# Attention maxima read bank by bank instead of a key row at a time

## The chip, the cores and the metric

The kernel runs on one core of a Trainium2 chip. The metric is the device time of one launch in microseconds (us), the median of three runs. The five engines of a core run their own instruction streams and meet only at semaphores: TensorE (PE, its weight loads are shown as PEld), VectorE (DVE), ScalarE (ACT), GpSimd (POOL) and SyncE (SP).

## The reference, cut to what matters

A transformer layer on x of shape (4, 1024, 128), float32:

```
xn = layernorm(x)
c_q = xn @ W_DQ + b_DQ ; c_kv = xn @ W_DKV + b_DKV
q = [c_q @ W_UQ + b_UQ , c_q @ W_QR + b_QR]      per head, 8 heads
k = [c_kv @ W_UK + b_UK, xn @ W_KR + b_KR]
attn = softmax(q k^T / sqrt(160), over the 1024 keys)
o = (attn @ v) @ W_O + b_O
moe = top-2 of 8 experts, gelu(xn w1 + b1) w2 + b2, weighted
out = x + o + moe
```

The softmax needs, for each of the 4 x 8 x 1024 queries, the maximum of its 1024 scores. The weights are folded, so that a score is one product over 64 latent rows; the kernel carries each number as a rounded high part and a low remainder. The maxima are taken from the high parts of the scores.

## The kernel before, in words

Attention is cut into 16 blocks (`NBLOCKS`), each of one batch, 512 queries and 4 heads. A block has 16 units (`BLOCK`), so there are 256 (`UNITS`). The main loop on every engine goes over slots u = 0 to 255, and slot u does two different things:

- the scores, exponentials and context of unit u: `scores(u, 0)` and `scores(u, 1)` on TensorE (L1145, two matmuls each), `exponentials(u)` on ScalarE (L625), and in every even slot `add_context(u - 1)` (L1163: 4 heads, eight matmul records);
- the maxima of a later unit m = u + 22 (`LEAD` = 22): `maxima(m)` on TensorE (L1182) writes 128 queries x 1024 keys of high-part scores into `mx`, two banks of PSUM, with one matmul of 512 columns each, and VectorE reduces the 1024 columns to one column of `mcol` (L985 to L987).

`mx` is there once. So `maxima(m)` first waits for `max_done` of the unit before (L1191), and the reduction waits for `max_ready` (L985). Units m = 0 to 21 (m < `LEAD`) come in slots u = -22 to -1, a prologue in which every second one may use another place, `sc[1]` (`early_max`). Their waits count in the same semaphores.

The order of instructions on each engine is written out by hand. In an odd slot TensorE has scores(u, 0), the maxima, scores(u, 1), then what `aux_in_slot` names (`fill`: a query projection, a bias, sums, an output, or nothing in slot 9 of a block and where the named thing doesn't exist). In an even slot it has both scores, the maxima, a fill in slot 10 only (and slot 8 of the first block), then the context. VectorE has in each slot the reduction of m, then `read_aux(u - 1)` (for a query: `query_low`, L943) and in some slots more: `route` steps (the choice of experts) in slots 0 to 2 and 9 to 19, `invert_sums` in slot 10 ahead of the reduction.

In slot 10 of a block, after its maxima, `transpose_max` (L1091) waits for the 16 maxima of the next block and transposes their 16 columns of `mcol`; `max_rows` (L948) negates them, and SP moves them into a row of `q_l1` for the scores of the next block. Between slot 127 and 128 (`EXPERTS_AT`) the experts run (`experts`, L1252): they use `mx` and `aux` too, and wait for the last reduction (L1255). After slot 233 no maxima are left.

Of the kernel before, what the change touches and what calls it, by code (L numbers as in the profile page):

```python
# [10 lines left out]
AX = mybir.AxisListType  # L11

P = 128
# [112 lines left out]
def moe_transformer_layer(nc, x, up, weights, wo, consts, w1, w2, out):  # L126
    with ExitStack() as ctx:
        def sb(name, shape, dt=FP32):
            return ctx.enter_context(nc.sbuf_tensor(name, shape, dt))

        def sem(name):
            return ctx.enter_context(nc.semaphore(name))
# [21 lines left out]
        q_l1 = sb("q_l1", [P, RING, QC], FP32R)  # L154
        mcol = sb("mcol", [P, 2, BLOCK])
        mrow = sb("mrow", [BLOCK, P], FP32R)
# [132 lines left out]
        max_ready = sem("max_ready")  # L289
        max_done = sem("max_done")  # L290
        maxT_ready = sem("maxT_ready")
        max_moved = sem("max_moved")
# [135 lines left out]
        def _(pool):  # L428
# [8 lines left out]
            pool.memset(uq3[:, :], 0.0).then_inc(prep_zeroed, 1)  # L437
            pool.wait_ge(prep_zeroed, 1)
            pool.memset(k_h1[KD:P, :].bitcast(FP32), 1.0).then_inc(ones_set, 1)
            pool.wait_ge(ones_set, 1)  # L440
# [236 lines left out]
        def _(dve):  # L677
# [299 lines left out]
            def slot(u):  # L977
                b, s = u // BLOCK, u % BLOCK
                if u == 0:
                    route(0)  # L980
                if b > 0 and s == 10:
                    invert_sums(b - 1)
                m = u + LEAD
                if m < UNITS:
                    dve.wait_ge(max_ready, m + 1)  # L985
                    dve.reduce_max(mcol[:, m // BLOCK % 2, m % BLOCK:m % BLOCK + 1],  # L986
                                   sc[1] if early_max(m) else mx, AX.X).then_inc(max_done, 1)  # L987
                if u != EXPERTS_AT:
                    read_aux(u - 1)
                use = aux_in_slot(u)  # L990
                if use and use[0] == "max":
                    max_rows(use[1])
                if u < 0:
                    beside(u + LEAD)
                if 0 <= u < 3:
                    route(u + 1)
                if 9 <= u < 20:
                    route(u - 5)

            dve.wait_ge(rstd_ready, 2)  # L1000
            normalise(2)
# [26 lines left out]
        def _(pe):  # L1028
# [62 lines left out]
            def transpose_max(b):  # L1091
                pe.wait_ge(max_done, (b + 1) * BLOCK)
                pe.transpose(aux[0:BLOCK, 0:P], mcol[:, b % 2, :], ident).then_inc(maxT_ready, 1)

# [50 lines left out]
            def scores(u, i):  # L1145
# [6 lines left out]
                if u == 1:  # L1152
                    pe.wait_ge(max_done, LEAD)
                if u >= 2:
# [8 lines left out]
            def add_context(u):  # L1163
# [5 lines left out]
                if b == NBLOCKS - 1 and kt == added(b):  # L1169
                    pe.wait_ge(max_done, UNITS)  # L1170
                for h in range(GROUP):
# [10 lines left out]
            def maxima(m):  # L1182
# [6 lines left out]
                earlier = [n for n in range(m) if early_max(n) == early_max(m)]  # L1189
                if earlier:  # L1190
                    pe.wait_ge(max_done, earlier[-1] + 1)  # L1191
                place = sc[1] if early_max(m) else mx
                at, q, tile = block_of(b)[0] * S, ring(b, h), slice(t * P, (t + 1) * P)
                for c in range(NC):
                    last = pe.matmul(place[:, c * QC:(c + 1) * QC], q_hh[:, q, tile],  # L1195
                                     k_lh[:, at + c * QC:at + (c + 1) * QC], start=True, stop=True)
                last.then_inc(max_ready, 1)

# [53 lines left out]
            def experts():  # L1252

                add_context(EXPERTS_AT - 1)
                pe.wait_ge(max_done, EXPERTS_AT + LEAD)  # L1255
                slots_in(0)
# [122 lines left out]
```

## Time and profile before

| | |
|---|---|
| median of 3 runs | 842.82 us (841.72 to 843.68) |
| profiled execution, its own time | 841.18 us |
| span from first to last instruction | 839.4 us |
| mean granted TensorE clock | 0.984 of 2.4 GHz |
| busy: PE, PEld, DVE, ACT, POOL | 95%, 58%, 65%, 48%, 70% |

The span is 1.8 us shorter than the execution's own time: what lies around it is not in the trace. Stages by the span: preparation and prologue to about 80 us; slots 0 to 127 to about 393 us; the experts to about 545 us; slots 128 to 255 to the end. Rows of the timeline read: start, length, engine, line, operation, output<-input, count, and in brackets how long the engine was idle before and what released it. Matmuls overlap each other in such rows, since each record holds the whole way through the array: the pace is the distance between starts. For two merged matmuls (x2) the second start is the merged length minus the length of one.

### The profile page before, as it was taken

To read this page: it belongs to the slowest core of one execution; us is meant where nothing else is said; L and a number is where in the kernel's file an instruction comes from. 1 tells how busy PE (TensorE), PEld (TensorE's weight loads), DVE (VectorE), ACT (ScalarE), POOL (GpSimd) and SP (SyncE) were. 2 spreads that over 40 slices of the span, in tenths; PEclk is the share of its full clock that TensorE was granted. 3 is DMA by queue.
4 is the path that set the end of the run, shared out by engine and by line. 5 is a ranking of instruction groups with operands and counts; after the bars stand their busy time and mean duration, and the time that the engine had idled before them with its cause. 6 is when DMAs were issued, how large, how long until landed. Compare 5 with 4: busy or idle time off the path is not lost.

```text
span 839.4 us, 12468 instructions
## 1 busy us (share of the span) xinstructions
PE 793.7 (95%) x4284; PEld 488.3 (58%) x4284; DVE 541.7 (65%) x881; ACT 404.1 (48%) x606; POOL 587.6 (70%) x361
## 2 busy tenths in 40 slices
PE   6787879999999999999999999999999999999996
PEld 5554434555555555554889989855555555555543
DVE  5889687656565565655778877766566666656303
ACT  3452434555455555554434434445555555554552
POOL 2470553979999999994354555578879797796980
PEclk9897999999999999999999999999999999999999
DMA  9930000111111111113677777522202121000120
GB/s 249 182 101 2 1 1 7 40 43 46 43 52 53 43 49 40 49 30 105 166 205 216 214 212 215 161 39 58 39 5 40 27 40 27 14 6 10 40 62 28
DMA packets 62966, 62.10 MB, mean 74 GB/s; under 512 B 10551, under 2 KB 47287, under 8 KB 62871
## 3 DMA queue, kind: packets, MB, share of 16 engines
q1 hardware_dynamic: 48504, 43.54, 20.5%
q0 software_dynamic: 5696, 13.58, 6.3%
q10 hardware_dynamic: 8704, 4.20, 1.8%
q8 instruction: 35, 0.57, 0.3%
q14 instruction: 27, 0.22, 0.1%
HBM read 41.89 MB, written 18.88 MB: 72 GB/s over the span
## 4 chain that ended last, share of the span: by engine, by line
PE 82%; DVE 9%; DMA 4%; ACT 2%; issue 2%; SPq 1%; DVEq 0%; ACTq 0%
PE ps L1158 16%; PE ps L1172 15%; PE ps L1195 14%; PE ps L1159 13%; PE ps L1240 5%; PE ps L1118 5%; PE ps L1230 4%; DVE mcol L986 3%; DMA w_t<-w 2%; PE ps L1082 2%; PE ps L1125 1%; ACT probs L637 1%; PE ps L1050 1%; DMA xg<-x_sorted 1%; PE ps L1221 1%
## 5 line engine op out<-in xcount | busy, mean ns | idle before, releaser
L986 DVE TENSOR_REDUCE mcol<-ps 128x1 f32<-128x1024 f32 x256 | 313.0, 1224 | 200.8 <-PE ps L1195 200.3
L637 ACT ACTIVATE probs<-ps 128x1024 f32<-128x1024 f32 x256 | 260.1, 1024 | 266.8 <-PE ps L1159 263.7
L472 POOL TENSOR_TENSOR psum<-psum,probs 128x1024 f32<-128x1024 f32 x134 | 318.4, 2444 | 3.1 <-ACT probs L637 2.1
L1158 PE MATMUL ps<-q_hh,k_lh 128*128 128x512 f32 x512 | 220.3, 430 | 0.0
L1159 PE MATMUL ps<-q_l,k_h 67*128 67x512 f32 x512 | 204.6, 400 | 0.0
L1195 PE MATMUL ps<-k_lh,q_hh 128*128 128x512 f32 x512 | 170.7, 416 | 21.1 <-DVE mcol L986 17.2
L1158 PEld LDWEIGHTS ps<-q_hh,k_lh 128*128 128x128 f32 x512 | 97.4, 190 | 134.6 <-ACT probs L637 104.0
L472 POOL TENSOR_TENSOR psum<-probs 128x1024 f32<-128x1024 f32 x32 | 77.9, 2446 | 101.2 <-PE ps L1118 64.2
L1172 PE MATMUL ps<-probs,ckv 128*32 128x512 f32 x1024 | 136.4, 605 | 2.4 <-ACT probs L637 2.4
L497 POOL DMA_INDIRECT y_of_tokens<-y_out,dst_of x78 | 75.5, 968 | 85.0 <-DVE y_out L930 73.2
L1195 PEld LDWEIGHTS ps<-k_lh,q_hh 128*128 128x128 f32 x512 | 84.8, 195 | 70.6 <-issue 61.6
L1159 PEld LDWEIGHTS ps<-q_l,k_h 67*128 67x128 f32 x512 | 97.9, 191 | 15.7
L590 ACT ACTIVATE h_t<-ps,w_t 128x256 f32<-128x256 f32 x156 | 61.1, 475 | 83.6 <-PE ps L1230 81.4
L1240 PE MATMUL ps<-h_t,w_t 128*128 128x256 f32 x312 | 73.8, 380 | 0.0
L488 POOL DMA_INDIRECT x_sorted<-stage,slot_of x64 | 63.0, 984 | 12.8 <-issue 6.7
L1230 PE MATMUL ps<-xgT,w_hl 128*128 128x256 f32 x468 | 68.2, 295 | 0.7 <-DVE xgT L903 0.4
L1230 PEld LDWEIGHTS ps<-xgT,w_hl 128*128 128x128 f32 x468 | 60.4, 190 | 6.1 <-issue 4.5
L1240 PEld LDWEIGHTS ps<-h_t,w_t 128*128 128x128 f32 x312 | 56.3, 191 | 5.9
L1172 PEld LDWEIGHTS ps<-probs,ckv 128*32 128x32 f32 x1024 | 20.2, 108 | 48.7 <-issue 42.1
L595 ACT ACTIVATE q_hh<-ps 128x512 fp32r<-128x512 f32 x64 | 37.8, 591 | 12.1 <-PE ps L1082 12.0
L945 DVE TENSOR_TENSOR q_l<-ps,q_hh 64x512 fp32r<-64x512 f32 x64 | 43.0, 672 | 0.8 <-ACT q_hh L595 0.8
L451 POOL TENSOR_SCALAR xn<-acc,mv,rstd 128x128 f32<-128x128 f32 x20 | 15.7, 800 | 29.1 <-DVE rstd L709 29.1
(146 smaller groups left out, 577.4 us busy)
## 6 DMA issues: line engine op xcount, KB each, us to landing
w_t<-w SPq DMA_DIRECT2D x39, 258.5 KB, 2.8
w_t<-w SPq DMA_DIRECT2D x39, 256.0 KB, 3.1
x_sorted<-zero_row SPq DMA_DIRECT2D x1, 5070.0 KB, 33.3
xg<-x_sorted SPq DMA_DIRECT2D x39, 130.0 KB, 2.6
stage<-x_normalised ACTq DMA_DIRECT2D x32, 128.0 KB, 2.1
acc<-y_of_tokens POOLq DMA_DIRECT2D x8, 512.0 KB, 5.8
packed_w<-reciprocals SPq DMA_DIRECT2D x15, 256.0 KB
acc<-x SPq DMA_DIRECT2D x4, 512.0 KB, 7.0
```

Source lines behind the costliest of these rows:

```text
L472: pool.tensor_tensor(psum[:, pair, :], before, probs[:, u % PROBS, :], ALU.add).then_inc(pool_added, 1)
L488: pool.indirect_dma_start(out=xs_dram, out_offset=bass.IndirectOffsetOnAxis(ap=slot_of[:, k, t:t + 1], axis=0), in_=stage[:, t % STAGED, k ...
L497: pool.indirect_dma_start(out=y_dram, out_offset=bass.IndirectOffsetOnAxis(ap=dst_of[:, i % 4, a:a + 1], axis=0), in_=y_out[:, i % 4, a, : ...
L590: act.activation(h_t[:, i % 2, f * SLOTS:(f + 1) * SLOTS], ps[:, f * 512:f * 512 + SLOTS], ACT.Gelu, bias=w2_t[:, i % 3, FT * D + f:FT * D ...
L637: act.activation(probs[:, u % PROBS, :], sc[u % 2], ACT.Exp, scale=SCALE).then_inc(probs_ready, 1)
L986: dve.reduce_max(mcol[:, m // BLOCK % 2, m % BLOCK:m % BLOCK + 1], sc[1] if early_max(m) else mx, AX.X).then_inc(max_done, 1)
L1158: pe.matmul(sc[u % 2][:, here], k_lh[:, at:at + P], q_hh[:, q, :], start=True, stop=False)
L1159: last = pe.matmul(sc[u % 2][:, here], k_h1[0:QS, at:at + P], q_l1[0:QS, q, :], start=False, stop=True)
L1172: last = pe.matmul(cx[h * DC:(h + 1) * DC, :], ckv[:, block_of(b)[0] * KT + kt, :], probs[:, (u - 1 + h // 2) % PROBS, h % 2 * QC:(h % 2 + ...
L1195: last = pe.matmul(place[:, c * QC:(c + 1) * QC], q_hh[:, q, tile], k_lh[:, at + c * QC:at + (c + 1) * QC], start=True, stop=True)
L1230: last = pe.matmul(ps[:, f * 512:f * 512 + SLOTS], w1_hl[:, i % 2, w, f * P:(f + 1) * P], xgT[:, i % 2, v, :], start=(w == v), stop=(w == 1))
L1240: last = pe.matmul(mx[:, 512:512 + SLOTS], w2_t[:, i % 3, f * P:(f + 1) * P], h_t[:, i % 2, f * SLOTS:(f + 1) * SLOTS], start=(f == 0), st ...
```

## The change

Each of the two banks of `mx` gets its own signal both ways, for m >= `LEAD`. `maxima(m)` waits for bank c of the unit before just ahead of matmul c, and each of the two matmuls increments `max_ready` (before: one wait for both, one increment after both). VectorE takes two reductions of 512 columns, each behind its own wait and with its own increment of `max_done`, into two neighbouring columns of `mcol`, which now has a last axis of 2. For m < `LEAD` there is still one wait, one reduction and one increment, by 2; it fills the first of the two columns, and the second keeps a value of -3e38, which GpSimd writes once at the start (`lowest_set`, with a wait on GpSimd and one on VectorE). After the 16th unit of a block VectorE waits for its own `max_done` and joins the pairs with a third kind of reduction, 128 x 16 x 2 into `mbest`, and signals `max_joined`; `transpose_max` waits for that and reads `mbest`. All other waits on `max_done` count twice as far.

```diff
-        mcol = sb("mcol", [P, 2, BLOCK])
+        mcol = sb("mcol", [P, 2, BLOCK, NC])
+        mbest = sb("mbest", [P, BLOCK])
...
             pool.wait_ge(prep_zeroed, 1)
+            pool.memset(mcol[:, :, :, :], -3.0e38).then_inc(lowest_set, 1)
+            pool.wait_ge(lowest_set, 1)
             pool.memset(k_h1[KD:P, :].bitcast(FP32), 1.0).then_inc(ones_set, 1)
...
                 if m < UNITS:
-                    dve.wait_ge(max_ready, m + 1)
-                    dve.reduce_max(mcol[:, m // BLOCK % 2, m % BLOCK:m % BLOCK + 1],
-                                   sc[1] if early_max(m) else mx, AX.X).then_inc(max_done, 1)
+                    into = mcol[:, m // BLOCK % 2, m % BLOCK, :]
+                    if m < LEAD:
+                        dve.wait_ge(max_ready, NC * (m + 1))
+                        dve.reduce_max(into[:, 0:1], sc[1] if early_max(m) else mx, AX.X).then_inc(max_done, NC)
+                    else:
+                        for c in range(NC):
+                            dve.wait_ge(max_ready, NC * m + c + 1)
+                            dve.reduce_max(into[:, c:c + 1], mx[:, c * QC:(c + 1) * QC], AX.X).then_inc(max_done, 1)
+                    if m % BLOCK == BLOCK - 1:
+                        dve.wait_ge(max_done, NC * (m + 1))
+                        dve.reduce_max(mbest[:, :], mcol[:, m // BLOCK % 2, :, :], AX.X).then_inc(max_joined, 1)
...
+            dve.wait_ge(lowest_set, 1)
...
             def transpose_max(b):
-                pe.wait_ge(max_done, (b + 1) * BLOCK)
-                pe.transpose(aux[0:BLOCK, 0:P], mcol[:, b % 2, :], ident).then_inc(maxT_ready, 1)
+                pe.wait_ge(max_joined, b + 1)
+                pe.transpose(aux[0:BLOCK, 0:P], mbest[:, :], ident).then_inc(maxT_ready, 1)
...
                 earlier = [n for n in range(m) if early_max(n) == early_max(m)]
-                if earlier:
-                    pe.wait_ge(max_done, earlier[-1] + 1)
...
                 for c in range(NC):
+                    if earlier and (c == 0 or m >= LEAD):
+                        n = earlier[-1]
+                        pe.wait_ge(max_done, NC * n + (c + 1 if n >= LEAD else NC))
                     last = pe.matmul(place[:, c * QC:(c + 1) * QC], q_hh[:, q, tile],
                                      k_lh[:, at + c * QC:at + (c + 1) * QC], start=True, stop=True)
-                last.then_inc(max_ready, 1)
+                    if m >= LEAD:
+                        last.then_inc(max_ready, 1)
+                if m < LEAD:
+                    last.then_inc(max_ready, NC)
```

## Rows read from the trace of the kernel before

**Rows 1.** The page: span, shares of the engines, and the group of the reductions.
```profile
span 839.4 us, 12468 instructions
...
PE 793.7 (95%) x4284; PEld 488.3 (58%) x4284; DVE 541.7 (65%) x881; ACT 404.1 (48%) x606; POOL 587.6 (70%) x361
...
L986 DVE TENSOR_REDUCE mcol<-ps 128x1 f32<-128x1024 f32 x256 | 313.0, 1224 | 200.8 <-PE ps L1195 200.3
```

**Rows 2.** Busy time by stretch: from:to length, PE, PEld, DVE, ACT, POOL (count), clock, DMA.
```profile
84.00:92.00 8.00, 4.61 (x21) 2.27 (x21) 7.76 (x12) 2.43 (x3) 2.42 (x1) 1.00 0.00 0
...
116.00:124.00 8.00, 4.64 (x21) 2.19 (x21) 7.71 (x13) 3.21 (x5) 2.67 (x2) 1.00 0.00 1
...
140.00:390.00 250.00, 249.94 (x1316) 135.99 (x1313) 152.70 (x155) 131.98 (x185) 229.78 (x137) 1.00 0.16 48
```

**Rows 3.** The waits over the whole span: in total, times, longest.
```profile
PE ps L1195 <- DVE mcol L986: 17.2, 17, 2.5
```

**Rows 4.** Timeline, slots 1 and 2 of block 3, with a query between.
```profile
206.17 0.40 PE L1159 MATMUL ps<-q_l,k_h 67*128 67x512 f32 x1
...
206.41 0.63 PE L1195 MATMUL ps<-k_lh,q_hh 128*128 128x512 f32 x2
...
207.08 1.23 DVE L986 TENSOR_REDUCE mcol<-ps 128x1 f32<-128x1024 f32 x1 [0.32 <-PE ps L1195]
...
207.35 0.39 PE L1082 MATMUL ps<-xq,wq_abs 128*128 128x512 f32 x1
...
207.58 0.40 PE L1158 MATMUL ps<-q_hh,k_lh 128*128 128x512 f32 x1
...
208.28 0.40 PE L1159 MATMUL ps<-q_l,k_h 67*128 67x512 f32 x1
...
208.52 0.64 PE L1195 MATMUL ps<-k_lh,q_hh 128*128 128x512 f32 x2
...
209.09 1.07 PE L1172 MATMUL ps<-probs,ckv 128*32 128x512 f32 x8
```

**Rows 5.** Timeline, slots 3 and 4 of block 8, with nothing between.
```profile
552.28 0.63 PE L1195 MATMUL ps<-k_lh,q_hh 128*128 128x512 f32 x2
...
552.95 1.22 DVE L986 TENSOR_REDUCE mcol<-ps 128x1 f32<-128x1024 f32 x1 [0.32 <-PE ps L1195]
...
553.92 0.39 PE L1159 MATMUL ps<-q_l,k_h 67*128 67x512 f32 x1
...
554.32 0.70 PE L1195 MATMUL ps<-k_lh,q_hh 128*128 128x512 f32 x2
554.96 1.06 PE L1172 MATMUL ps<-probs,ckv 128*32 128x512 f32 x8
```

**Rows 6.** Timeline of PEld alone: first and last load of L1195 after 0.40 idle.
```profile
153.95 0.30 PEld L1195 LDWEIGHTS ps<-k_lh,q_hh 128*128 128x128 f32 x2 [0.41 <-issue]
...
782.07 0.30 PEld L1195 LDWEIGHTS ps<-k_lh,q_hh 128*128 128x128 f32 x2 [0.41 <-issue]
```

**Rows 7.** Timeline, the maxima and the transpose of slot 10, block 3.
```profile
228.12 0.71 PE L1195 MATMUL ps<-k_lh,q_hh 128*128 128x512 f32 x2
...
228.67 0.27 PE L1093 MATMUL ps<-packed_w,mcol 128*16 128x128 f32 x1
```

**Rows 8.** Groups of DVE by shape, and one row of the timeline with three reductions.
```profile
L822 DVE TENSOR_REDUCE ctxn<-w_t 128x32 f32<-128x256 f32 x2 | 0.8, 420 | 0.1
...
L709 DVE TENSOR_TENSOR rstd<-rstd 128x8 f32<-128x8 f32 x4 | 0.7, 168 | 0.1
...
76.66 3.47 DVE L986 TENSOR_REDUCE mcol<-ps 128x1 f32<-128x1024 f32 x3
```

**Rows 9.** Timeline, TensorE released by VectorE: prologue, slot 3, slot 129.
```profile
72.00 0.37 PE L1093 MATMUL ps<-packed_w,mcol 128*16 128x128 f32 x1 [1.01 <-DVE mcol L986]
...
92.24 1.02 PE L1195 MATMUL ps<-k_lh,q_hh 128*128 128x512 f32 x2 [2.53 <-DVE mcol L986]
...
547.96 0.71 PE L1195 MATMUL ps<-k_lh,q_hh 128*128 128x512 f32 x2 [0.95 <-DVE mcol L986]
```

More of the change, by code:

```diff
@@ L290, in moe_transformer_layer @@
         max_done = sem("max_done")
+        max_joined = sem("max_joined")
+        lowest_set = sem("lowest_set")
         maxT_ready = sem("maxT_ready")
@@ L1152, in scores @@
                 if u == 1:
-                    pe.wait_ge(max_done, LEAD)
+                    pe.wait_ge(max_done, NC * LEAD)
                 if u >= 2:
@@ L1169, in add_context @@
                 if b == NBLOCKS - 1 and kt == added(b):
-                    pe.wait_ge(max_done, UNITS)
+                    pe.wait_ge(max_done, NC * UNITS)
                 for h in range(GROUP):
@@ L1254, in experts @@
                 add_context(EXPERTS_AT - 1)
-                pe.wait_ge(max_done, EXPERTS_AT + LEAD)
+                pe.wait_ge(max_done, NC * (EXPERTS_AT + LEAD))
                 slots_in(0)
```

## The prediction

> **What bounds the kernel now.** I read the page first. TensorE is busy for 95% of the span, VectorE for 65% [rows 1], so a change that adds VectorE time and takes away TensorE waits looks good on average; but an average mixes stages. The view by stretch separates them. From 140 to 390 us TensorE is busy for 249.9 of 250 us and VectorE for 153 [rows 2]: there the kernel is bound by TensorE. In 84 to 92 and 116 to 124 us VectorE is busy for 7.8 and 7.7 of 8 us and TensorE for 4.6 [rows 2]: in these stretches (the routing steps) VectorE is the bound, and time added to it counts.
>
> The view of waits says what the edited wait costs: TensorE waited 17.2 us for the maxima's reduction, 17 times [rows 3]. By that row nothing is left to gain in the long stages, since most of the sum lies in the prologue and the routing. I did not trust it, since a matmul's record holds the way through the array and hides a short gap. So I read starts. With a query between, the starts are 207.35, 207.58 and, three further on, 208.28: 0.233 us per matmul of 512 columns. The maxima follow at 208.52 (0.24) and the context at 209.09: 0.81 us from the last score matmul to the context [rows 4]. Where nothing lies between the odd and the even slot, the last score matmul starts at 553.92, the maxima at 554.32, the context at 554.96: 1.04 us [rows 5]. The reduction before had ended at 552.95 + 1.22 = 554.17, 0.15 before the maxima start. This is a wait for VectorE that the waits don't list: 0.17 us ahead of the first maxima matmul and 0.06 ahead of the second. In the timeline of weight loads it shows as 0.40 us of idle instead of 0.15 to 0.19. From 140 us on there are 16 of these, the first at 153.95 and the last at 782.07 [rows 6]: slot 10 of blocks 1 to 13, and three other slots without a fill.
>
> **The price of the parts, step by step.**
>
> The two reductions. No row has a reduction of 512 columns. One of 1024 takes 1.224 us [rows 1], one of 256 takes 0.420 [rows 8], so 1.047 ns per column and 0.69 us for 512. Three in a row take 3.47 us, so each starts 1.12 us after the one before, 0.10 before that one's recorded end [rows 8]. Two halves thus end 0.59 + 0.69 = 1.28 us after the first begins: +0.05 us per unit. The bounds are 0 (half of 1.224 each) and +0.15 (no overlap). I take 0.05, because the three reductions show the overlap on the same tiles.
>
> The trace shows an overlap of 0.10 us per reduction [rows 8]. The Trainium skill ("VectorE: DVE Perf Modes", section "The DRAIN you can't avoid") says that the next operation does not start until the pipe is empty, and so to keep the number of operations low. By that rule each unit would cost VectorE 0.15 and the sum below would be smaller by about 1 us; the row speaks for less.
>
> When they end. VectorE begins 0.67 us after the first maxima matmul (206.41 to 207.08 in rows 4, 552.28 to 552.95 in rows 5). The first bank is complete one matmul, 0.23 us, earlier, so the first half begins at +0.44, and the second ends 0.23 - 0.05 = 0.18 us before the whole reduction did. In the timeline of rows 5: halves from 552.72, the first ends 553.41, the second 554.00. With the 0.15 us from end to release, bank 0 is free at 553.56 and bank 1 at 554.15. TensorE wants them at 554.15 and 554.39. Both waits are gone, with 0.24 us to spare at the second; at the price without overlap 0.14 is left. What comes next there is TensorE's own pace. Saved: 1.04 - 0.81 = 0.23 us, 16 times: **-3.7 us**. In slots with a fill nothing was lost (0.24 against 0.233) and nothing is won.
>
> The added wait and increment on TensorE, 234 units. The wait stands between the two loads. Two waits already stand ahead of the first maxima matmul, and it starts 0.24 after its predecessor (206.17 to 206.41, 208.28 to 208.52) against 0.233 without [rows 4]. The query matmul carries an increment and is followed in 0.23 (207.35 to 207.58) [rows 4]. So I take nothing. The bound above is the 0.33 us from the second maxima matmul (208.52 + 0.24) to the context, where a wait stands and the kind of matmul changes [rows 4]: 0.10 more than the pace, times 234 = +23 us. The nearest rows are the first two; below zero it cannot be, since nothing is taken off.
>
> The join, 16 times. A small VectorE operation takes 0.17 us, a reduction of 256 elements 0.42 [rows 8]; the join reads 32 and I take 0.19. It waits for the second half's recorded end, so with the lost overlap it costs VectorE 0.3 (0.2 to 0.55). In slot 10 the transpose starts 0.55 us after the maxima (228.12 to 228.67) [rows 7]. In the times of rows 5 the join would end at 554.00 + 0.02 + 0.19 = 554.21 and release at 554.36; the transpose, at 554.15 + 0.55 at the latest and 554.62 at the earliest, is not held. With 0.42 for the join it is at the edge (554.59). `invert_sums` begins 0.1 to 0.2 later, and SP's queue behind it with it (the reciprocals, then the maxima's move); the next block, which needs them, begins six slots or over 10 us later. In the prologue the join is in the open: TensorE waited 1.01 us with the transpose for VectorE at 72.00 [rows 9], on a stretch that goes on into VectorE's first routing step: **+0.3 us**.
>
> The routing stretches. Some 3 units in the first and 8 in the second lie on VectorE's chain: 11 x 0.05 = +0.55. Against it stand the places at which TensorE is released by it. At 92.24 it starts both maxima matmuls after the whole reduction, 1.02 us for the two, with starts some 0.39 apart [rows 9] (the granted clock is at its lower level, 1.2 GHz, there); afterwards the second follows 0.15 us behind the second half: -0.39 + 0.05 = -0.34. The exit from the second stretch is like it at full clock, starts 0.31 apart as at 547.96 [rows 9]: -0.26. The count of experts' tokens waits on VectorE behind a reduction, which ends earlier: -0.18. Together **-0.2**, bounds -0.8 and +1.2 (at 0.15 per unit).
>
> The return from the experts. At 547.96 TensorE had waited 0.95 us for a whole reduction [rows 9]. The halves end 0.18 earlier and the second matmul need not come 0.31 after the first: **-0.5**.
>
> At the start GpSimd writes `mcol` ahead of `k_h1`: some 0.15 us on an engine that is idle soon after, ahead of a consumer over 10 us later; nothing. If that cover were gone it would be that 0.15. The waits for m < 22 are as many as before.
>
> **The sum**: -3.7 + 0.3 - 0.2 - 0.5 = -4.1 us. The profiled execution took 841.18 us (span 839.4, 1.8 around it): 837.1. The median of the runs shown is 1.64 above it, 842.82, so for the median I forecast **838.7 us**, -0.5%. A change within 0.2% (1.7 us: 841.1 to 844.5) is what a measurement of this kernel can't tell from none.
>
> **The rivals.**
>
> *TensorE pays for each bank* (the slower side). The extra wait lies between the two loads of `maxima`, and every matmul of the main loop queues behind it. If load and increment hold the second matmul back by x, all 234 units pay: the gain is gone at 4.1/234 = 18 ns, and the kernel is slower by over 0.2% from 25 ns. At the bound of 0.10 us it is 842.82 - 4.1 + 23 = 862. For it: TensorE has no slack at all [rows 2]. Against it: both waits ahead of the first matmul together cost at most 10 ns [rows 4]. I give it 15 in 100, 844.5 to 862. The Trainium skill ("TensorE: Matmul & The Clock Gate", section "The cost: per-tile semaphore tail") says that increments on each matmul serialize, 26.3 ns for each. By that it would be 6.2 us, and 844.9 in the end; the query row, with its increment and the next start 0.23 later, doesn't bear it out for matmuls in sequence. Of the 15 this is 4.
>
> *A little of it*: 5 to 17 ns per unit, or half of the stalls stay since the fresh wait for bank 1 is seen late. With 10 ns, 2.3 us go back: 841.0; with 15 ns, or half the stalls and the price without overlap, 842. The 0.24 against 0.233 in rows 4 speaks for a few ns. 19 in 100, 841.1 to 844.5.
>
> *The clock too*: TensorE's wait of 2.53 us ahead of 92.24 [rows 9] is followed by matmuls at the lower level, 1.2 GHz: some ten starts 0.2 us further apart, 2 us. The first bank's matmul starts some 0.4 us earlier afterwards. If the clock then does not fall, 2 us more are won: 836.7. For it: the shorter waits of the second routing stretch left the clock at 1.00 [rows 2]. Against it: a wait of 2.1 us is nearer to 2.5 than to those. 8 in 100. The opposite can befall the prologue for the same price and is in the case before.
>
> *The plain case*, as summed: 58 in 100, 837.3 to 841.
>
> **Chances and range.** Faster by over 0.2%: 58 + 8 = 66 in 100. Within 0.2%: 19. Slower: 15. The range that holds it 8 times in 10 runs from 836.2 to 843.0: it leaves out the slower side and the far end of the two cases beside it. The plain case's own range is 837.3 to 841.
>
> **What would show it.** In the profile after: reductions of 512 columns near 0.69 us and VectorE busy some 35 us more by its records (234 x 0.15), though its chain is only 0.05 longer per unit. Weight loads of L1195's successor with 0.40 idle gone from 140 us on. In slots 3 and 4 of block 8, 0.81 us from the last score matmul to the context. A block before the experts shorter by 0.2 to 0.25 us. The starts of the two maxima matmuls 0.23 apart, and the first score matmul after them 0.23 later: if either is 0.25 or more in slots with a query, the slower case is on. The transpose of slot 10 not held by the join. The prediction is wrong if the second bank's wait opens gaps, or if the 0.40 us idle was something other than the wait for VectorE and stays.

## The result: 0.5% faster as forecast, at a level outside the range

The changed kernel takes 835.13 us in the median of 20 executions (831.88 to 838.63). The kernel before, run beside it, takes 838.89 us (835.05 to 845.17). The ratio, taken over all executions of both, is 0.9946, with a 95% interval of 0.9926 to 0.9966: 4.5 us less, 2.9 to 6.2 (the two medians lie 3.8 us apart). I had forecast 4.1 us less, but as a level of 838.7 with a range of 836.2 to 843.0, and 835.13 lies outside it. The level came from three executions of the kernel before (842.82 in the median), and these lay in the upper part of its own spread.

The page of the profile after (span, shares of the engines, the groups of the reductions and of the maxima's matmuls; columns as in [rows 1]):

```profile
span 830.7 us, 12742 instructions
...
PE 788.2 (95%) x4284; PEld 500.6 (60%) x4284; DVE 559.0 (67%) x1131; ACT 404.2 (49%) x606; POOL 587.5 (71%) x362
...
L998 DVE TENSOR_REDUCE mcol<-ps 128x1 f32<-128x512 f32 x468 | 301.4, 686 | 175.1 <-PE ps L1211 174.6
...
L1211 PE MATMUL ps<-k_lh,q_hh 128*128 128x512 f32 x512 | 170.9, 413 | 18.2 <-DVE mcol L994 6.7
```

A reduction of 512 columns takes 0.686 us (0.69 forecast). VectorE has 17 us more of busy time (35 forecast; the page counts overlapping records once) and the kernel is shorter all the same, since TensorE's pace sets it. The waits of TensorE for the reductions (L994 and L998 in this kernel) are 13.2 us now where [rows 3] had 17.2:

```profile
PE ps L1211 <- DVE mcol L994: 6.7, 8, 2.3
PE ps L1211 <- DVE mcol L998: 6.5, 7, 2.0
```

So the listed waits fell by 4.0 us, nearly the gain. That is a coincidence: they lie in the prologue, the routing slots and the return from the experts, and in the long stages, where most of the gain was made (see the stages below), the list has none before or after.

Slots 3 and 4 of block 8, the timeline that answers to [rows 5], and slot 10 of block 3, with the join, to [rows 7]:

```profile
547.14 0.39 PE L1174 MATMUL ps<-q_l,k_h 67*128 67x512 f32 x1
547.37 0.64 PE L1211 MATMUL ps<-k_lh,q_hh 128*128 128x512 f32 x2
...
547.94 1.07 PE L1187 MATMUL ps<-probs,ckv 128*32 128x512 f32 x8
```

```profile
224.76 1.29 DVE L998 TENSOR_REDUCE mcol<-ps 128x1 f32<-128x512 f32 x2 [0.25 <-PE ps L1211]
...
226.08 0.18 DVE L1001 TENSOR_REDUCE mbest<-mcol 128x16 f32<-128x32 f32 x1
...
226.20 0.63 PE L1211 MATMUL ps<-k_lh,q_hh 128*128 128x512 f32 x2
...
226.66 0.27 PE L1108 MATMUL ps<-packed_w,mbest 128*16 128x128 f32 x1
```

The last score matmul of slot 4 starts at 547.14, the maxima at 547.37 and the context at 547.94: 0.80 us, where [rows 5] had 1.04. The two halves end 1.29 us after the first starts (1.28 forecast). The join takes 0.18, and the transpose starts 0.46 after the maxima, where [rows 7] had 0.55: the join does not hold it. No weight load of the maxima has more than 0.05 us of idle ahead of it between 140 us and the experts, or after slot 131.

**Stages.** The start of the sums (L1118 before, L1133 after) marks slot 3 of each block. In the chain of waits (start, length, what), before:

```profile
211.76 2.71 PE ps L1118 x24
249.18 2.71 PE ps L1118 x24
286.57 2.71 PE ps L1118 x24
323.94 2.71 PE ps L1118 x24
361.35 2.71 PE ps L1118 x24
```

and after:

```profile
210.06 2.71 PE ps L1133 x24
247.13 2.71 PE ps L1133 x24
284.21 2.71 PE ps L1133 x24
321.28 2.71 PE ps L1133 x24
359.53 2.78 PE ps L1133 x24
```

A block takes 37.40 us before and 37.07 after: 0.33 less. After the experts it is 36.55 and 36.21. But for single longer ones (by up to 0.4 us, after the experts), these lengths repeat to some 0.02 us within a profile and from one profile to the next, and are the measure for the experiments ("block" means the first of the two from here on). The last interval of the second fence is 38.25, 1.2 us too long, and is explained below. From the first mark to the sums before the experts, and from block 8's mark to the last, the profile after is 1.2 and 1.8 us shorter; the first would be twice that without the long interval. The rest of the 8.7 us between the two spans lies in stages that scatter: the first mark comes anywhere from 135.1 to 140.3 us in the 15 kernels whose prologue has whole reductions, and the stretch from the last sums before the experts to block 8's mark takes 190 to 196 us.

### The profile page after: what moved, and what is told of

Same layout as the page of the kernel before. It is cut to its first block, busy times and chain, and to the rows that moved or that the text cites. A ratio compares the mean times of both kernels' runs of the same rounds, so it can differ in the third digit from the quotient of the medians.

```text
span 830.7 us, 12742 instructions
## 1 busy us (share of the span) xinstructions
PE 788.2 (95%) x4284; PEld 500.6 (60%) x4284; DVE 559.0 (67%) x1131; ACT 404.2 (49%) x606; POOL 587.5 (71%) x362
## 4 chain that ended last, share of the span: by engine, by line
PE 83%; DVE 9%; DMA 3%; issue 2%; ACT 2%; SPq 1%; DVEq 0%
PE ps L1173 17%; PE ps L1187 15%; PE ps L1211 14%; PE ps L1174 13%; PE ps L1259 6%; PE ps L1249 5%; PE ps L1133 5%; DMA w_t<-w 2%; DVE mcol L998 2%; DVE mcol L994 2%; PE ps L1097 2%; PE ps L1140 2%; ACT probs L643 1%; PE ps L1065 1%; PE ps L1240 1%
## 5 line engine op out<-in xcount | busy, mean ns | idle before, releaser
L998 DVE TENSOR_REDUCE mcol<-ps 128x1 f32<-128x512 f32 x468 | 301.4, 686 | 175.1 <-PE ps L1211 174.6
L643 ACT ACTIVATE probs<-ps 128x1024 f32<-128x1024 f32 x256 | 260.0, 1024 | 260.3 <-PE ps L1174 251.7
L1211 PEld LDWEIGHTS ps<-k_lh,q_hh 128*128 128x128 f32 x512 | 97.8, 195 | 52.4 <-issue 22.7
## 6 DMA issues: line engine op xcount, KB each, us to landing
x_sorted<-zero_row SPq DMA_DIRECT2D x1, 5070.0 KB, 32.1
```

The lines of the kernel that those rows point to most:

```text
L643: act.activation(probs[:, u % PROBS, :], sc[u % 2], ACT.Exp, scale=SCALE).then_inc(probs_ready, 1)
L998: dve.reduce_max(into[:, c:c + 1], mx[:, c * QC:(c + 1) * QC], AX.X).then_inc(max_done, 1)
```

## The experiments

Sixteen runs, each beside the kernel before on the same chip. Ratios are to it, with 95% intervals.

| kernel | ratio | block, us | after the experts, us |
|---|---|---|---|
| before | 1 | 37.40 | 36.55 |
| after | 0.9946 (0.9926 to 0.9966) | 37.07 | 36.21 |
| e1_last | 1.0082 (1.0058 to 1.0106) | 37.83 | 36.98 |
| e2_rest | 0.9992 (0.9975 to 1.0010) | 37.37 | 36.50 |
| e3_signals | 0.9999 (0.9974 to 1.0023) | 37.40 | 36.56 |
| e4_halves | 1.0119 (1.0094 to 1.0144) | 38.12 | 37.23 |
| e7_last_ones | 1.0089 (1.0050 to 1.0128) | 37.83 | 36.96 |
| e8_halves_ones | 1.0115 (1.0063 to 1.0168) | 38.05 | 37.27 |
| e9_by_two | 1.0002 (0.9981 to 1.0023) | 37.39 | 36.53 |
| e10_read_early | 0.9955 (0.9923 to 0.9987) | 37.12 | 36.25 |
| e12_dve_two | 1.0142 (1.0080 to 1.0203) | 38.14 | 37.30 |
| e13_last_single | 0.9979 (0.9951 to 1.0007) | 37.15 | 36.30 |
| e14_single | 0.9957 (0.9933 to 0.9982) | 37.07 | 36.22 |
| e5_all | 0.9919 (0.9889 to 0.9949) | 37.07 | 36.22 |
| e16_after | 0.9959 (0.9937 to 0.9981) | 37.07 | 36.22 |
| e11_refill_early | 0.9983 (0.9964 to 1.0003) | 37.07 | 36.20 |
| e15_fewer_adds | 0.9976 (0.9954 to 0.9998) | 37.07 | 36.22 |
| e17_route_whole | 0.9912 (0.9891 to 0.9932) | 37.07 | 36.21 |

Two more, e18_again and e19_prologue, stand at the end.

### Which units, and what the pieces cost

```diff
# e1_last, e2_rest: only some units in halves
+def is_split(m):
+    return m >= LEAD and m % BLOCK == BLOCK - 1      # e1_last
+    return m >= LEAD and m % BLOCK != BLOCK - 1      # e2_rest
-                    if m < LEAD:
+                    if not is_split(m):
# e3_signals: kernel before, two waits and two increments on TensorE
+                    if earlier and (c == 0 or m >= LEAD):
+                        pe.wait_ge(max_done, earlier[-1] + 1)
...
+                    if m >= LEAD:
+                        last.then_inc(max_ready, 1)
# e4_halves: kernel after, both banks waited for on both sides
-                            dve.wait_ge(max_ready, NC * m + c + 1)
+                            dve.wait_ge(max_ready, NC * (m + 1))
...
-                    if earlier and (c == 0 or m >= LEAD):
+                    if earlier and c == 0:
+                        pe.wait_ge(max_done, NC * (earlier[-1] + 1))
...
+                last.then_inc(max_ready, NC)
```

> The change for the last maxima of each block alone (slot 9, whose refill in slot 10 had no fill ahead of it): 15 units of 234 are taken in halves, the join stays. Theory A (the gain is the hidden stall of 0.23 to 0.25 us at the refill in slot 10): a block before the experts goes from 37.39 to 37.14 us, one after them from 36.56 to 36.31, and the whole is 3.3 us shorter, -0.4%. Theory B (every unit gains a little, since its place comes free earlier): 1/16 of the gain, 0.02 us per block, and the whole the same as before within 0.1%.

> The other part of the change: all units from 22 on in halves but the last of each block (slot 9), which keeps one wait, one reduction, one signal. Theory A: the stall of slot 10 stays (0.40 us from start to start there) and a block is shorter by the 0.02 us per even slot that the two traces show, some 0.1 us; three stalls elsewhere (0.7 us), the return from the experts (0.5 us) and these make -2 to -3 us, -0.3%. Theory B: nearly the whole gain of the change, -0.5%, and 0.3 us per block.

> The kernel before with the signals of the change on TensorE and without its halves: each of the two maxima matmuls (from unit 22 on) has its own wait and its own increment, but both wait for the whole reduction of the unit before, and VectorE waits for both and reduces 1024 columns. Theory A: a wait already satisfied and an increment cost nothing on TensorE: blocks of 37.39 and 36.56 us as before, the whole within 0.1%. Rival (increments and waits serialize, the Trainium skill's 26.3 ns, page TensorE: Matmul & The Clock Gate, section The cost: per-tile semaphore tail): +0.42 us per block, +6 us, +0.7%.

> The halves without their signals: VectorE takes two reductions of 512 columns, but waits for both banks ahead of them, and TensorE waits for both of them ahead of its first matmul. It prices the halving. Theory A (two halves end 0.05 to 0.06 us after where the whole would): the slot 10 stall grows by 0.05 and other even slots by up to 0.05 where no slack is left: blocks longer by 0.05 to 0.3 us, the whole by 1 to 5 us. Rival (no overlap between reductions, +0.15 each, the Trainium skill's page VectorE: DVE Perf Modes, section The DRAIN you can't avoid): slots with a fill stall too, blocks longer by 0.15 at slot 10 and 0.1 in five even slots, 0.6 us per block, the whole 10 us longer.

e3_signals is clear: 37.40 us, no difference. An extra satisfied wait and an extra increment on TensorE cost nothing, and my slower rival falls. The Trainium skill ("TensorE: Matmul & The Clock Gate", section "The cost: per-tile semaphore tail") prices an increment at 26.3 ns where every tile's matmul increments a semaphore; of that nothing is seen here, for matmuls in sequence, where 16 of them would be 0.42 us per block.

e1_last went against both theories: a block 0.43 us *longer*. e4_halves is 0.72 longer, beyond what I expected with overlap, and nearer to the 0.6 of its rival, two reductions without overlap. The timeline decides against that rival all the same: two halves end 1.29 us after the first starts, and without overlap it would be 1.37. And e2_rest gains almost nothing, though 14 of 15 units of a block are in halves. Its weight loads, in the view of PEld alone, show that slot 10 alone stalls, and by more than in [rows 6]:

```profile
229.94 0.30 PEld L1216 LDWEIGHTS ps<-k_lh,q_hh 128*128 128x128 f32 x2 [0.48 <-issue]
```

There are 13 such loads, so the stalls stay where theory A has them; but elsewhere only 0.03 to 0.05 us per block are won, where it had 0.1, and the whole is 0.9992 and not 0.997. But what had made e1_last slower was in neither theory.

### What had made e1_last slow

Units that stay whole increment both semaphores by 2 in e1_last, on TensorE and on VectorE, so that the waits can count alike. My first suspicion was TensorE's.

```diff
# e7_last_ones: e1_last, each maxima matmul increments by 1
-                    if is_split(m):
-                        last.then_inc(max_ready, 1)
-                if not is_split(m):
-                    last.then_inc(max_ready, NC)
+                    last.then_inc(max_ready, 1)
# e8_halves_ones: the same in e4_halves (m >= LEAD)
# e9_by_two: kernel before, only this
-                    dve.wait_ge(max_ready, m + 1)
+                    dve.wait_ge(max_ready, NC * (m + 1))
...
-                last.then_inc(max_ready, 1)
+                last.then_inc(max_ready, NC)
# e10_read_early: kernel after, TensorE waits for both halves
-                    if earlier and (c == 0 or m >= LEAD):
+                    if earlier and c == 0:
+                        pe.wait_ge(max_done, NC * (earlier[-1] + 1))
```

> As e1_last (halves for the last unit of each block alone), but from unit 22 on each maxima matmul increments max_ready by 1, where e1_last had the second increment it by 2. Theory A1 (a TensorE increment by 2 reaches VectorE some 0.1 us late, and the loop between the two engines has no slack in any slot; that is why e1_last was slower): the block before the experts goes to 37.15 us, the one after them to 36.3, VectorE begins 0.67 us after the first maxima matmul again. Theory C (the join, the two-column layout or the memset of mcol made e1_last slow): about 37.8 and 37.0 as in e1_last.

> As e4_halves (two reductions of 512 columns, but both banks waited for on both sides), with increments of 1 on each maxima matmul from unit 22 on instead of one of 2. It prices the halving alone. Theory A1: the halves end 0.05 us later and the loop is at its edge in every slot, so about 0.03 us in each of 14 slots and 0.05 more in slot 10: a block of 37.7 to 37.9 us against 37.40 before and 38.12 in e4_halves. If only slot 10 were at its edge: 37.45. If reductions did not overlap (+0.15): over 38.5.

> The kernel before, with a single thing changed: the second maxima matmul of each unit increments max_ready by 2 instead of 1, and VectorE waits for twice the count. Theory A1: VectorE begins 0.75 to 0.80 us after the first maxima matmul instead of 0.67, a block takes some 38.1 us against 37.40 and 37.3 against 36.56, and the whole is 10 to 12 us slower. If an increment by 2 is free: no difference.

> One half of the changed signalling: VectorE reads bank 0 as soon as its matmul is done (as in the change), but TensorE waits for both reductions ahead of its first matmul (as before). By the arithmetic of the prediction VectorE ends 0.18 us earlier than before, and the stall to be removed was 0.15 to 0.17 us in slot 10 and 0.02 elsewhere: nearly all of the gain is kept, a block of 37.07 to 37.12 us against 37.07 after and 37.40 before. If the gain needs the early refill: 37.2 to 37.4.

The suspicion was wrong: TensorE's increment by 2 is free (e9_by_two 37.39), and e7_last_ones stays at 37.83. That left VectorE's increment, the layout and the join.

```diff
# e12_dve_two: kernel before, only this, and all waits on it doubled
-                                   sc[1] if early_max(m) else mx, AX.X).then_inc(max_done, 1)
+                                   sc[1] if early_max(m) else mx, AX.X).then_inc(max_done, NC)
# e13_last_single: e7_last_ones, whole reductions increment by 1; waits count by
+def done(m):
+    return sum(1 + is_split(n) for n in range(m))
# e14_single: the same with is_split(m) = m >= LEAD
# e5_all: is_split(m) = True, the halves of units 8 to 21 in their own place
```

> The kernel before, with a single thing changed: each reduction increments max_done by 2 instead of 1, and all waits on it count twice as far. In e1_last and e7_last_ones VectorE began each whole reduction 0.06 us late after the matmul's end, and the increment of TensorE by 2 is ruled out (e9_by_two). Theory A2: VectorE's increment by 2 is what costs, 0.06 us per unit, and since the loop has no slack a block takes 38.0 us against 37.40 and the whole is some 9 us slower. Rival: the two-column layout of mcol, or the join; then there is no difference here.

> As e7_last_ones (halves for the last unit of each block alone), but every reduction increments max_done by 1 and the waits count so. Theory A2: the 0.06 us of lateness is gone, the stall of slot 10 too, a block takes 37.15 us and after the experts 36.3, the whole 0.4% faster than before. Rival (layout or join): 37.8 us as in e7_last_ones.

> The change with each increment by 1: only the 22 units of the prologue differ from it (their matmuls and reductions incremented by 2). Theory A2: blocks as in the change (37.07 and 36.21 us), the prologue and first block up to 0.06 us x 22 = 1.3 us shorter. Rival: no difference.

> The change carried on into the prologue: all 256 units in halves, each bank with its signals, no increment by 2 anywhere. If the prologue is bound by the wait between the two engines, as slot 10 was: the sums of block 1 come 1 to 2 us earlier than in the change. If it is bound by VectorE's own time: 22 x 0.06 = 1.3 us later. Blocks afterwards as in the change.

e12_dve_two differs from the kernel before in one number, and is 1.4% slower, 0.74 us per block. Its timeline around a reduction in block 3:

```profile
219.07 0.30 PEld L1195 LDWEIGHTS ps<-k_lh,q_hh 128*128 128x128 f32 x2 [0.23 <-issue]
219.11 0.69 PE L1195 MATMUL ps<-k_lh,q_hh 128*128 128x512 f32 x2
219.90 1.22 DVE L986 TENSOR_REDUCE mcol<-ps 128x1 f32<-128x1024 f32 x1 [0.95 <-PE ps L1195]
...
221.25 0.30 PEld L1195 LDWEIGHTS ps<-k_lh,q_hh 128*128 128x128 f32 x2 [0.26 <-issue]
```

The second matmul starts 0.29 after the first and lasts 0.40, so it ends at 219.80, and the reduction starts 0.10 later. In [rows 5] this gap is 0.04 (552.28 + 0.63 to 552.95). Both gaps hold throughout: in the median of the reductions between 160 and 350 us it is 0.106 us here and 0.037 in the kernel before, and no single one is under 0.105 here. The reduction is no longer than before and releases TensorE as before: it ends at 221.12 and the load comes 0.13 later (0.12 in the median, as before). What an increment by 2 costs is 0.07 us ahead of the start of the reduction that carries it. It is not the one after it that is late. In e1_last, one slot after the two halves and the join, which all increment by 1, stands a whole reduction that increments by 2:

```profile
231.94 0.63 PE L1216 MATMUL ps<-k_lh,q_hh 128*128 128x512 f32 x2
...
232.68 1.23 DVE L999 TENSOR_REDUCE mcol<-ps 128x1 f32<-128x1024 f32 x1 [0.51 <-PE ps L1216]
```

The matmuls end at 232.57 and it starts 0.11 later. The first halves, each behind a whole reduction that increments by 2, start 0.04 after their matmul in the same trace.

The Trainium skill ("Trainium Kernel Development and Optimization", section "Key Constraints") asks for increments by 1 on compute semaphores; on VectorE this case shows a price for more, on TensorE none.

With that, e13_last_single gives the block that theory A had said of e1_last: 37.15 us. (Its whole is 0.9979, with an interval that takes in 1, where 0.996 was expected.) The last unit of each block alone is worth 0.25 of the 0.33 us. The rest, 0.08, is less in e2_rest (0.03), whose one whole reduction per block increments by 2: hence 0.48 and not 0.41 of idle in slot 10. e14_single, with no increment by 2 left, has the blocks of the change, and of the 1.3 us forecast for its prologue nothing can be seen; in e12_dve_two some two thirds of the prologue's reductions start right behind earlier work of VectorE, as in the kernel before, and there an increment by 2 costs nothing. e5_all has the lowest ratio so far, 0.9919, but its interval overlaps that of e14_single beside it (0.9933 to 0.9982).

### The loop has slack in only two slots of sixteen

e8_halves_ones prices the halving cleanly: 0.06 us more per reduction makes a block 0.65 us longer, 0.04 per unit (0.3 to 0.5 were expected). That is most of it in nearly every slot, and not only in slot 10, where I had seen the stall. The rows ahead of those in [rows 4], of the kernel before, say why:

```profile
204.94 1.23 DVE L986 TENSOR_REDUCE mcol<-ps 128x1 f32<-128x1024 f32 x1 [0.89 <-PE ps L1195]
...
206.28 0.32 PEld L1195 LDWEIGHTS ps<-k_lh,q_hh 128*128 128x128 f32 x2 [0.15 <-issue]
```

The reduction ends at 206.17 and the load of the next maxima starts at 206.28, 0.11 later. In the slot after it ends at 208.31 [rows 4] and the load starts at 208.43. In the long stages of the kernel before this distance is 0.115 to 0.117 us in 184 of 209 units. The 25 others lie in slot 4 of a block, behind the long sums, with 1.8 to 2.7 us, and in slot 14, with 0.64. I had read the 0.15 of idle as the cost of two waits. After the change these loads have at most 0.05 us of idle ahead of them: it was VectorE, in 14 slots of 16, and the matmul pipeline hid all but 0.02 us of it in even slots. Where halves end 0.18 earlier, or the second bank is wanted 0.23 later, either is enough: e10_read_early keeps 0.28 of the 0.33 us per block, e11_refill_early all of it.

### The rest of the gain, and what is given back

```diff
# e16_after: the change again
# e11_refill_early: kernel after, VectorE waits for both banks
-                            dve.wait_ge(max_ready, NC * m + c + 1)
+                            dve.wait_ge(max_ready, NC * (m + 1))
# e15_fewer_adds: e5_all, and in added(b)
+    if b == EXPERTS_AT // BLOCK - 2:
+        return ADDED - 1
# e17_route_whole: units 22 to 41 whole, one instruction with two outputs
+    return not LEAD <= m < LEAD + 20
...
+    dve.reduce_max(into, mx.rearrange("p (c q) -> p c q", c=NC), AX.X).then_inc(max_done, 1)
```

> The changed kernel again, on the chip of the three runs beside it. Theory A (the forecast difference held and the level of the executions is what moved): the ratio to the kernel before is 0.993 to 0.998, blocks of 37.07 and 36.21 us to 0.02, one of 38.3; only the stages ahead of block 1 and of the experts differ from the profile after, by up to 3 us. Theory R (the change gives more than forecast somewhere): the ratio is under 0.992.

> The other half of the changed signalling: TensorE refills each bank as soon as its reduction is done (as in the change), but VectorE waits for both matmuls ahead of its first reduction (as before). The second half ends 0.05 us later than the whole did, but holds only the second matmul, which is wanted 0.23 us after the first, so 0.18 us are won at the refill, as many as by reading early: a block of 37.07 to 37.15 us against 37.40 before. If the second bank's wait were a new stall: 37.3 or more.

> The kernel of e5_all (all units in halves) with block 6 giving GpSimd one key tile fewer to add (8 instead of 10 additions of 2.4 us), which TensorE sums instead (4 more heads, 0.9 us). In all kernels with short blocks the sums of block 6 come 38.1 to 38.3 us after those of block 5 instead of 37.1. Theory P (GpSimd, busy for 92% of this stretch, ends its last addition too late for shorter blocks): this interval goes to 37.1 and the next from 31.2 to 32.1, and the whole is 0.4 us shorter than e5_all. Rival (an instruction fetch, or chance): it stays at 38.3.

> Halves in the prologue and from unit 42 on; units 22 to 41, whose slots carry the routing steps, have one wait, one signal and one reduction instruction (1024 columns into two outputs). The prediction gave the halves -0.2 us there (shorter releases of TensorE against 0.05 us more per unit on VectorE). Theory: no difference to e5_all that can be measured, with the time from the first routing copy to the last of the slots (78.82 to 139.03 us, so 60.2 in e5_all, 59.95 before) within 0.5 us.

e16_after has 0.9959: the difference held, and its blocks agree to 0.01 us. In e11_refill_early the blocks are short as in the change, yet its ratio is 0.9983; its first mark came at 139.8 us, among the latest (more of this at the end of the section).

The interval of 38.1 to 38.3 us stands in every kernel with blocks of 37.15 us or less, but for e15_fewer_adds. Timeline of the kernel after:

```profile
357.05 2.38 POOL L478 TENSOR_TENSOR psum<-psum,probs 128x1024 f32<-128x1024 f32 x1
...
359.53 1.06 PE L1133 MATMUL ps<-psum,packed_c 128*32 128x512 f32 x8 [1.18 <-issue]
```

and of the kernel before:

```profile
358.31 2.39 POOL L472 TENSOR_TENSOR psum<-psum,probs 128x1024 f32<-128x1024 f32 x1
...
361.27 1.07 PE L1118 MATMUL ps<-psum,packed_c 128*32 128x512 f32 x8
```

The sums of block 6 need GpSimd's last addition. Before, it ended at 360.70 and the sums came 0.57 later, on TensorE's own pace. GpSimd is busy 229.8 of 250 us here [rows 2] and cannot follow shorter blocks: after, its addition ends at 359.43 and TensorE waits 1.18 us for it. e15_fewer_adds takes two additions away, and the interval is 37.07. But the next grew from 31.2 to 33.3 us and not to 32.1, since TensorE then waits 1.23 us for exponentials, which had waited for the longer sums (timeline, and a row of the waits from 358 us on):

```profile
364.02 0.50 PE L1181 MATMUL ps<-q_hh,k_lh 128*128 128x512 f32 x1 [1.23 <-ACT probs L650]
```

```profile
ACT probs L650 <- PE ps L1141: 6.4, 1, 6.4
```

The cause of this interval is settled. The cure as tried is worth nothing: the two intervals together take 70.38 us, and 69.50 in e5_all. The whole is 0.9976, where 0.4 us less than e5_all was expected.

e17_route_whole has 57.0 us from the first routing copy to the last slot table, where e5_all has 60.2; but its prologue ended 4 us later. Its ratio and that of e5_all were under the change's, and the third kernel with halves in the prologue, e15_fewer_adds, was not. Two last runs:

```diff
# e18_again: e17_route_whole once more
# e19_prologue: e17_route_whole, but
+    return m < LEAD
```

> The kernel of e17_route_whole again (halves in the prologue and from unit 42 on, the routing units whole), the candidate to beat both kernels. It had 0.9912 of the time before in four executions; e15_fewer_adds, which shares its prologue and its later stages but for 0.9 us, had 0.9976, so one of them is off. If the prologue's halves are worth something: 0.990 to 0.994. If not: 0.995, as the change.

> Halves in the prologue alone (units 0 to 21); all later units have one wait and one reduction instruction, whose 1024 columns go to two outputs. It tells what the prologue's halves are worth, and whether the reduction with two outputs takes longer than one with one. Theory: blocks of 37.40 and 36.55 us as before, the two-output reduction 1.22 us; the first score matmul of slot 0 1 to 2 us earlier than before at the same granted clock; the ratio 0.997 to 1.000.

e18_again takes 832.13 us, ratio 0.9911 (0.9890 to 0.9932), nearly what e17_route_whole had. It is faster than the kernel before; that this kernel is faster than the change is shown by e17_route_whole, whose interval lies below that of e16_after on the same chip. e19_prologue takes 834.93, ratio 0.9942 (0.9923 to 0.9962), under the 0.997 to 1.000 expected, with blocks of 37.38 and 36.50 us: almost none of its gain is in the blocks. The waits of its sibling e18_again between 26 and 84 us show TensorE held 3.1 us by halves of units 0 to 21 and 3.0 by the first whole one, at the first routing step, where the kernel before waited 8.2 for whole ones in the same stretch:

```profile
PE ps L1222 <- DVE mcol L1009: 3.1, 3, 1.8
PE ps L1222 <- DVE mcol L1004: 3.0, 1, 3.0
```

What that is worth in time is not shown. From the first maxima matmul to the first score matmul the five kernels with halves in the prologue take 50.3 us on average (49.0 to 53.4) and the fifteen without 51.3 (50.9 to 52.1), so 1 us, and the ranges overlap.

The length of the stage behind it goes with the granted clock more closely than with any edit. From the first routing copy to the last slot table four profiles take 56.9 to 57.1 us: e9_by_two, e17_route_whole, e18_again and e19_prologue. In these four the clock falls to its lower level once within the stretch. In the sixteen others it is at that level two or three times there, and they take 59.2 to 63.3 us, e11_refill_early with its late mark 63.3. The kernel before, and then e9_by_two, whose only edit costs nothing in the blocks (columns as in [rows 2]):

```profile
84.00:88.00 4.00, 2.90 (x15) 1.84 (x16) 3.81 (x8) 2.43 (x3) 0.31 (x1) 1.00 0.00 0
88.00:92.00 4.00, 1.71 (x11) 0.43 (x10) 3.95 (x4) 0.00 (x0) 2.12 (x1) 1.00 0.00 0
92.00:96.00 4.00, 3.76 (x10) 2.95 (x10) 1.91 (x3) 1.29 (x3) 0.75 (x1) 0.57 0.00 0
```

```profile
84.00:88.00 4.00, 3.69 (x9) 2.94 (x10) 3.83 (x9) 1.51 (x2) 0.00 (x0) 0.50 0.00 0
88.00:92.00 4.00, 4.00 (x18) 1.93 (x17) 3.31 (x7) 1.02 (x1) 2.31 (x1) 0.76 0.00 0
92.00:96.00 4.00, 3.98 (x21) 2.00 (x20) 2.27 (x2) 2.06 (x3) 2.75 (x3) 1.00 0.00 0
```

In the kernel before TensorE is busy for 1.7 of 4 us from 88 us on, and then the clock falls; in e9_by_two the lower level comes earlier, from 83 to 90 us, and does not come back at 92. Which comes first, the idle time or the lower level, the profiles do not tell. But 3 us of difference in this stage can come with halves or without them. The 5 us between the medians of e15_fewer_adds and e17_route_whole (61.8 and 57.0 us in this stage), and a part of e19_prologue's gain, may be no more than that; one profile of each kernel cannot say how often its other executions go one way or the other.

## Why the forecast held and the range did not

- **The level.** This step failed: "so for the median I forecast 838.7 us", from 842.82. The kernel before, executed 25 times beside the fourth set of four, took 834.73 us at a mean granted clock of 0.984 and 842.60 at 0.970. It is one program; its executions differ that much. The clock is not all of it, as 839.16 us came at 0.987. My range carried the doubt of the difference (-6.6 to +0.2) and none of the level, which three executions could not fix. On the 838.89 measured beside it, the same -4.1 gives 834.8.
- **The stalls in slot 10.** Right in mechanism and size: 0.25 us in slot 10 (0.23 forecast), by e13_last_single.
- **The other slots.** "In slots with a fill nothing was lost (0.24 against 0.233) and nothing is won" missed: 0.08 us per block was won there, some 1.1 us. And the picture behind it, one tight slot and loose ones, was wrong; the loop was tight in 14 slots of 16 (e8_halves_ones, and the 0.115 us from reduction to load).
- **The halves on VectorE.** +0.06 us per unit (0.05 forecast), from 1.29 against 1.23. Two halves of 0.686 one after the other would be 1.37, so they overlap. The Trainium skill ("VectorE: DVE Perf Modes", section "The DRAIN you can't avoid") says that the next operation does not start until the pipe is empty, and goes on that one which is not held starts earlier. The prediction took up only the first half; the 1.29 us go with the second.
- **TensorE's price per bank.** None, as taken (e3_signals). The slower case never began.
- **The join.** 0.18 to 0.19 us (0.19 forecast), covered in slot 10. The +0.3 of the prologue can't be seen: from the first maxima matmul to the first score matmul it is 50.85 us before and 50.86 after, but 51.96 in e16_after, the same kernel again.
- **The routing stretch.** From the first copy to the last slot table 59.95 us before, 59.58 after: -0.4, -0.2 forecast. e16_after has 59.68, and the clock falls at much the same two places in all three. In e9_by_two, with an edit that has nothing to do with halves, the clock did not fall at 92 us, and the stage is 2.9 us shorter than before (2 forecast for that case). With the change that case did not come: TensorE's wait at slot 3 fell from 2.53 to 2.00 us, and the clock fell to its lower level, 1.2 GHz, all the same:

```profile
91.36 1.30 PE L1211 MATMUL ps<-k_lh,q_hh 128*128 128x512 f32 x2 [2.00 <-DVE mcol L998]
...
92.46 0.63 PE L1173 MATMUL ps<-q_hh,k_lh 128*128 128x512 f32 x1
92.88 0.63 PE L1174 MATMUL ps<-q_l,k_h 67*128 67x512 f32 x1
```

- **The return from the experts.** From the first maxima matmul after the experts to the score matmul behind the next maxima it was 2.69 us and is 2.22: -0.5, as forecast. The wait of 0.95 us [rows 9] is 0.18:

```profile
539.52 0.73 PE L1211 MATMUL ps<-k_lh,q_hh 128*128 128x512 f32 x2 [0.70 <-DVE y_out L936]
...
540.90 1.01 PE L1211 MATMUL ps<-k_lh,q_hh 128*128 128x512 f32 x2 [0.18 <-DVE mcol L998]
541.74 0.40 PE L1173 MATMUL ps<-q_hh,k_lh 128*128 128x512 f32 x1
```

- **Given back.** 1.2 us in block 7, to GpSimd. I had the row with its 229.8 of 250 us and took it into no rival. So -4.1 came out near -4.5 with two terms missing, -1.1 and +1.2, that nearly cancel: that the sum is so close is in part luck.

## What to carry to other kernels

A loop of two engines over one buffer can be tight in nearly every turn without one listed wait: compare the end of the one's instruction with the start of the other's next load, and where the distance is the same 0.115 us nearly each time, that is the loop, and 0.06 us more in VectorE's part of it made each block 0.65 us longer. When the bound engine gets faster, look next at the engine that is busy over 90% of that stretch, whatever its share of the span. Before a change is credited with 3 us in a stage where the granted clock moves, count in both profiles how often the clock is at its lower level there. A forecast of a difference and a forecast of a level are two forecasts, and three executions give only the first.

## What the runs showed of the hardware beyond that

- A reduction on VectorE that increments its semaphore by 2 itself starts 0.07 us later behind the matmul that releases it; here that was 1.4% of the kernel. The same on TensorE cost nothing.
- One reduction of 1024 columns into two outputs takes 1.225 us, as long as into one (1.224) [rows 1], in e19_prologue:

```profile
L1004 DVE TENSOR_REDUCE mcol<-ps 128x2 f32<-128x1024 f32 x234 | 286.6, 1225 | 193.2 <-PE ps L1222 192.8
```

- Open: why e4_halves has 0.07 us more per block than e8_halves_ones, where only TensorE's increment by 2 differs, free in e9_by_two; and what e19_prologue's 0.6% is made of. In its profile the first mark comes 2.7 us earlier than in the kernel before, with one low stretch of the clock instead of two in the routing stage, and the way from the last sums before the experts to block 8's mark is 2.8 us shorter; both vary by more than that among kernels that do not differ there.
